# Eight-core graph attention layer with ffn: one row application placed a gelu later, one half tile placed in the bridge

## The chip, the cores and the metric

One Trainium2 chip, all 8 cores. Each core computes 8 of the 64 graphs and talks to no other core. The time is the device time of the slowest core in microseconds. On a core, TensorE (PE, with its weight loads PEld), VectorE (DVE), ScalarE (ACT), GpSimd (POOL) and SyncE (SP, which issues the DMAs here) run their own instruction streams and wait for each other through semaphores.

## The reference

x is 64 graphs of 128 nodes by 512 features in fp32, adj a 0/1 matrix of 128 x 128 for each. Cut to what matters:

```python
h = jnp.maximum(_layernorm(x), 0.0)
eq, nk, nv = _lin(h, n2e_q), _lin(h, n2e_k), _lin(h, n2e_v)
edge = _ln(_attn(eq, nk, nv, adj.T) + h, norm1)          # 8 heads of 64
nq, ek, ev = _lin(h, e2n_q), _lin(edge, e2n_k), _lin(edge, e2n_v)
node = _ln(h + _attn(nq, ek, ev, adj), norm2)
y = _ln(node + _lin(_gelu(_lin(node, ffn_w1)), ffn_w2), norm3)   # 512 -> 2048 -> 512
out = x + y
```

Masked scores are -inf before the softmax.

## The kernel before

A core has two groups of 4 graphs (512 rows). A group goes through layer 0 (node to edge attention), a bridge (projections of the edge rows), and layer 1 (edge to node attention); after both groups comes one ffn of 32 tiles (16 for each group). Products are made in parts: each fp32 operand is split into a rounded high part and a remainder, and a product is three matmuls (high·high, high·low, low·high).

Everything is ordered by one list of steps written out by hand: `attention_steps(g)` and `ffn_steps()`. Each engine walks through the same list and picks the steps that are its own, so its place in the list is the order on the engine. There is no scheduler. What is needed to read the steps:

- A layer has 8 units, two for each graph (even and odd heads). For a unit: `scores` (PE, L1058, both units of a graph at once), `shift` (DVE: masks and subtracts the peak, L889 and L893), `exp` (ACT, L747), `pt` (PE transposes the probabilities, L1067), `pt_evac` (ACT copies them out, L736), `av` (PE multiplies by the values, L1080), `norm` (DVE: reciprocal L901, scaling L907), `add_h` (POOL adds h, L632).
- When a graph's two units are done, `ln_row` makes its layer norm factors (DVE statistics L802 and L804, then POOL L593, L595, L597), and `apply` (ACT, L753) writes the normalised rows. `turn` (PE, L983) transposes them, `turned` (ACT L692, then DVE L820 and L822) stores them as moving operand for the next projections.
- `half` is half a projection tile: 6 matmuls of 512 columns (L1014). Two halves make a tile, then `evac` takes it out of its bank (ACT L712, or DVE L845 for the v and ev tiles). Halves are laid between the attention steps so that PE has work while a softmax runs. `L0_HALVES` says how many halves each of the 8 units of layer 0 gets, between `pt` of the unit before and its `av`. What is left of the layer's 14 halves goes ahead of the 16 halves of the bridge, in one queue.
- `prep` takes the ffn weights, 32 pieces of 256 KB: a load into one of two row buffers (SP, L556; the load of piece i+2 waits for `prep_lo` of piece i), `prep_hi` (ACT, L769), `prep_lo` (DVE, L925). Pieces 22 to 31 are prepared in ffn tiles 0 to 9.
- Ffn tile f: `gelu` (ACT, L776 for the first 8, whose up projections were made in layer 1), `split` (DVE, L932 and L934, waits for `down` of tile f-2), `down` (PE, 12 matmuls, L1023, waits for the split).

Graph b of run 2g+layer has `apply(run, b)`. In group 1 the last two are `apply(2, 3)` (layer 0, in the bridge) and `apply(3, 3)` (layer 1, which falls into the ffn). The rows of `apply(3, 3)` are read by a transpose in ffn tile 12.

Of the kernel before, what the change touches and what calls it, by code (L numbers as in the profile page):

```python
# [79 lines left out]
TILE_NO = {tile: n for n, tile in enumerate(TILES)}  # L80

SCORE_ORDER = tuple((j, par) for j in range(HU) for par in range(2))
L0_HALVES = (2, 1, 2, 1, 2, 1, 2, 1)
L1_HALVES = (3, 2, 2, 2, 2, 2, 2, 3)
PREP_L1 = (0, 1, 2, 1, 2, 2, 0, 2)
FFN_PREPS = PREPS - 12 - sum(PREP_L1)
# [3 lines left out]
def attention_steps(g):  # L90

    out = []

    def turn(*what):
        out.extend([("turn",) + what, ("turned",) + what])

    first, last = g == 0, g == GROUPS - 1
    halves = []
    prep_no = [0, 0]

    def tiles(kinds, gg=g):
        for kind, m in kinds:
            n = TILE_NO[(kind, gg, m)]
            halves.extend([(n, 0), (n, 1)])

    def half(count):
        for n, part in halves[:count]:
            out.append(("half", n, part))
            if part == 1:
                out.append(("evac", n))  # L110
        del halves[:count]

    def finish(unit):
        out.extend([("pt", unit), ("pt_evac", unit)])

    def values(unit):
        out.extend([("av", unit), ("norm", unit), ("add_h", unit)])

    def prep(count):
        for _ in range(count):  # L120
            out.append(("prep_hi", prep_no[0]))
            prep_no[0] += 1

    def prep_lo():
        while prep_no[1] < prep_no[0]:
            out.extend([("prep_lo", prep_no[1]), ("prep_load", prep_no[1] + 2)])
            prep_no[1] += 1

    for u in range(UNITS):
        layer, v = divmod(u, LAYER_UNITS)  # L130
        unit = g * UNITS + u
        run = 2 * g + layer
        if u == 0:
            tiles(L0_TILES)
        if u == LAYER_UNITS:
            if last:
                tiles([("up", t) for t in range(EARLY_UPS)], 0)
            else:
                tiles(FIRST_TILES, 1)
        if v % 2 == 0:  # L140
            out.append(("scores", unit))
        out.append(("shift", unit))
        if u == 6:
            out.append(("turned", "edge", g, 0))
        prep_lo()
        has_prev = v > 0 or (u == 0 and not first)
        if has_prev:
            finish(unit - 1)
        if v % 2 == 0:
            if v >= 4:  # L150
                out.append(("apply", run, v // 2 - 2))
            elif layer == 0 and not first:
                out.append(("apply", run - 1, v // 2 + 2))
        if v % 2 == 0:
            out.append(("h_again", run, v // 2))
        if first and u in (5, 7):
            out.append(("relu_x", (u - 5) // 2))
        out.append(("exp", unit))
        if v in (3, 5, 7):
            out.append(("ln_row", run, (v - 3) // 2))  # L160
        if u == 1 and not first:
            out.append(("ln_row", run - 1, 3))
        if (last and u == 2) or (first and u == LAYER_UNITS + 2):
            out.append(("mask", run + 1))
        if (first and u == LAYER_UNITS) or (last and u == 0):
            out.append(("load_adj", run + 1))
        if first and u in (2, 4):
            out.append(("ln_x", (u - 2) // 2))
        half(L0_HALVES[v] if layer == 0 else 2 if last else L1_HALVES[v])
        if last:  # L170
            prep(1 if layer == 0 else PREP_L1[v])
        if last and u == 7:
            out.append(("load_early",))
        if has_prev:
            values(unit - 1)
        if u == 0:
            out.append(("load_h", run, 1))
            if first:
                out.extend([("load_x", 0), ("load_x", 1)])
        if v >= 2 and v % 2 == 0:  # L180
            if v // 2 + 1 < GB:
                out.append(("load_h", run, v // 2 + 1))
            elif not (last and layer == 1):
                out.append(("load_h", run + 1, 0))
        if first and layer == 1 and v == 4:
            out.extend([("prep_load", 0), ("prep_load", 1)])
        if first and u == UNITS - 1:
            out.append(("keep_stats",))
        if layer == 0 and v in (5, 7):
            out.append(("turn", "edge", g, v // 2 - 2))  # L190
        if u == LAYER_UNITS - 1:

            tiles(BRIDGE_TILES)
            other = ("h", 1) if first else ("n2", 0)

            def load_x(b):
                if first:
                    out.append(("load_x", b))

            def next_x(step, b):  # L200
                if first:
                    out.append((step, b))

            out.append(("turned", "edge", g, 1))
            half(1)
            finish(unit)
            out.append(("apply", run, 2))
            half(2)
            values(unit)
            out.extend([("load_h", run + 1, 1), ("turn", "edge", g, 2), ("ln_row", run, 3), ("turned", "edge", g, 2)])  # L210
            if first:
                out.extend([("turn",) + other + (0,), ("turn",) + other + (1,)])
            load_x(2)
            load_x(3)
            prep_lo()
            half(2)
            out.append(("apply", run, 3))
            half(1)
            out.append(("turn", "edge", g, 3))
            if last:  # L220
                out.extend([("turn",) + other + (0,), ("turn",) + other + (1,)])
            out.append(("turned", "edge", g, 3))
            if last:
                prep(2)
            half(3)
            out.extend([("turned",) + other + (0,), ("turned",) + other + (1,)])
            prep_lo()
            next_x("ln_x", 2)
            next_x("ln_x", 3)
            half(2)  # L230
            next_x("relu_x", 2)
            next_x("relu_x", 3)
            if last:
                turn(*other, 2)
            half(2)
            if first:
                turn(*other, 2)
            if last:
                turn(*other, 3)
            half(2)  # L240
            if first:
                turn(*other, 3)
            else:
                prep(2)
            half(3)
    if last:
        prep_lo()

        tiles([("up", EARLY_UPS), ("up", EARLY_UPS + 1)], 0)
        for i, (n, part) in enumerate(halves):  # L250
            if i == 1:
                finish(unit)
                out.append(("apply", run, 2))
            elif i == 2:
                values(unit)
            out.append(("half", n, part))
    assert last or not halves
    return out


def ffn_steps():

    out = []
    for f in range(GROUPS * FT):
        g, t = divmod(f, FT)
# [12 lines left out]
            out.append(("down", f))  # L278
        if f == 0:
            out.append(("ln_row", 3, 3))  # L280
        if f == 1:
            out.append(("apply", 3, 3))
        if f < FFN_PREPS:
            i = f + PREPS - FFN_PREPS
# [24 lines left out]
def program_steps():  # L309
    out = []  # L310
    for g in range(GROUPS):
        out.extend(attention_steps(g))
    preps = [s[1] for s in out if s[0] == "prep_hi"]
    assert preps == list(range(PREPS - FFN_PREPS))
    return out + ffn_steps()
# [864 lines left out]
```

## Time and profile before

| | us |
|---|---|
| median of 3 runs | 406.09 (405.07 to 406.11) |
| the profiled execution | 406.05 |
| its span, slowest core (core 6) | 404.1 |
| spans of the 8 cores | 402.0 to 404.1 |
| PE busy on core 6 | 390.0 |

The profiled execution's time is 1.95 us above its longest span, and next to the median of the runs. Times in the trace are from the start of the span of core 6. A timeline row gives the start, the duration, the engine, the line, the instruction with what it writes and reads, and in brackets how long the engine had been idle and who ended that. Matmuls are pipelined: a matmul of 512 columns is shown with about 0.39 us, but the next starts some 0.23 us after it, so what PE loses at a place is read from start to start, not from the idle time.

### The profile page before, as it was taken

To read this page: it belongs to the slowest core of one execution; us is meant where nothing else is said; L and a number is where in the kernel's file an instruction comes from. 1 tells how busy PE (TensorE), PEld (TensorE's weight loads), DVE (VectorE), ACT (ScalarE), POOL (GpSimd) and SP (SyncE) were. 2 spreads that over 40 slices of the span, in tenths; PEclk is the share of its full clock that TensorE was granted. 3 is DMA by queue.
4 is the path that set the end of the run, shared out by engine and by line. 5 is a ranking of instruction groups with operands and counts; after the bars stand their busy time and mean duration, and the time that the engine had idled before them with its cause. 6 is when DMAs were issued, how large, how long until landed. Compare 5 with 4: busy or idle time off the path is not lost. (4 is left out here: it accounts for less than half of the span.)

```text
span 404.1 us, 6060 instructions; the slowest of 8 cores (402.0 to 404.1 us)
## 1 busy us (share of the span) xinstructions
PE 390.0 (97%) x2132; PEld 327.3 (81%) x2132; DVE 234.1 (58%) x624; ACT 175.4 (43%) x312; POOL 101.0 (25%) x151
## 2 busy tenths in 40 slices
PE   8699999999999999999999999999999999999993
PEld 8478888878888888887888888788888888888882
DVE  3726777561455478965457765763892766322266
ACT  3437456735244557766735676532420111111032
POOL 3310033321022222231002322001970128900002
PEclk9999999999999999999999999999999999999997
DMA  8985001130003134261113412326300014000002
GB/s 189 317 247 185 2 27 28 28 105 0 2 26 94 63 106 107 81 188 47 54 52 93 115 57 78 105 78 131 105 0 0 28 52 114 18 0 0 2 0 104
DMA packets 18317, 30.55 MB, mean 76 GB/s; under 512 B 2032, under 2 KB 4080, under 8 KB 18288
## 3 DMA queue, kind: packets, MB, share of 16 engines
q1 hardware_dynamic: 18288, 30.18, 26.2%
q8 instruction: 17, 0.28, 0.3%
q14 instruction: 12, 0.10, 0.1%
HBM read 27.03 MB, written 3.15 MB: 75 GB/s over the span
## 5 line engine op out<-in xcount | busy, mean ns | idle before, releaser
L632 POOL TENSOR_TENSOR row<-row,h_row 128x256 f32<-128x256 f32 x32 | 23.9, 747 | 133.2 <-DVE row L907 133.2
L780 ACT ACTIVATE proj_k<-bank,bias_up 128x512 f32<-128x512 f32 x24 | 16.6, 691 | 79.6 <-PE bank L1014 79.6
L1014 PE MATMUL bank<-hT_hi,w_q_hi 128*128 128x512 f32 x96 | 39.6, 413 | 2.2 <-DVE w_q_lo L828 1.9
L1014 PE MATMUL bank<-hT_hi,w_q_lo 128*128 128x512 f32 x96 | 37.7, 392 | 0.0
L1014 PE MATMUL bank<-hT_lo,w_q_hi 128*128 128x512 f32 x96 | 37.4, 390 | 0.0
L932 DVE CAST act_hi<-proj_k 128x512 fp32r<-128x512 f32 x24 | 14.8, 617 | 36.7 <-PE bank L1023 36.1
L736 ACT ACTIVATE probT<-bank 128x512 f32<-128x512 f32 x32 | 19.1, 597 | 29.9 <-PE bank L1067 29.7
L889 DVE CUSTOM_DVE_ANT_0 prob<-bank,mask 128x128 f32<-128x128 f32 x128 | 29.4, 285 | 4.3 <-PE bank L1058 4.3
L747 ACT ACTIVATE prob<-prob 128x512 f32<-128x512 f32 x32 | 20.0, 626 | 22.9 <-DVE prob L893 22.9
L901 DVE RECIPROCAL recip<-bank 128x4 f32<-128x4 f32 x32 | 5.6, 176 | 34.6 <-PE bank L1080 34.4
L893 DVE TENSOR_TENSOR prob<-prob,peak 128x512 f32<-128x512 f32 x32 | 23.8, 745 | 1.1
L1014 PEld LDWEIGHTS bank<-hT_hi,w_q_hi 128*128 128x128 f32 x96 | 18.1, 188 | 6.5 <-issue 2.3
L934 DVE TENSOR_TENSOR act_lo<-proj_k,act_hi 128x512 fp32r<-128x512 f32 x24 | 22.5, 936 | 0.8
L1014 PEld LDWEIGHTS bank<-hT_hi,w_q_lo 128*128 128x128 f32 x96 | 18.0, 188 | 4.1
L1067 PE MATMUL bank<-ident,prob 128*128 128x128 f32 x128 | 20.1, 280 | 0.9 <-ACT prob L747 0.9
L1014 PEld LDWEIGHTS bank<-hT_lo,w_q_hi 128*128 128x128 f32 x96 | 18.1, 189 | 3.1
L1014 PE MATMUL bank<-hT_hi,w_k_hi 128*128 128x512 f32 x48 | 19.4, 404 | 0.0
L1014 PE MATMUL bank<-hT_hi,w_k_lo 128*128 128x512 f32 x48 | 18.8, 391 | 0.0
L1014 PE MATMUL bank<-hT_lo,w_k_hi 128*128 128x512 f32 x48 | 18.7, 389 | 0.0
L1080 PEld LDWEIGHTS bank<-val_v,probT 128*128 128x128 f32 x128 | 16.7, 191 | 1.3
L1080 PEld LDWEIGHTS bank<-val_ev,probT 128*128 128x128 f32 x128 | 16.7, 191 | 1.3
L1067 PEld LDWEIGHTS bank<-ident,prob 128*128 128x128 f32 x128 | 14.5, 145 | 3.6 <-ACT prob L747 1.2
(196 smaller groups left out, 1033.7 us busy)
## 6 DMA issues: line engine op xcount, KB each, us to landing
x_row<-in_ffn_w SPq DMA_DIRECT2D x32, 256.0 KB, 2.8
h_row<-in_x SPq DMA_DIRECT2D x18, 256.0 KB, 2.9
val_v<-in_x SPq DMA_DIRECT2D x8, 256.0 KB, 3.9
x_row<-in_x SPq DMA_DIRECT2D x6, 256.0 KB, 3.7
proj_q<-in_w_v SPq DMA_DIRECT2D x4, 256.0 KB, 7.4
proj_ek<-in_w_q SPq DMA_DIRECT2D x1, 1024.0 KB, 12.5
val_ev<-in_w_k SPq DMA_DIRECT2D x1, 1024.0 KB, 13.6
proj_q<-in_w_q SPq DMA_DIRECT2D x1, 1024.0 KB, 10.9
```

What stands on the lines that cost most here:

```text
L632: nc.gpsimd.tensor_tensor(dst, dst, parity_heads(h_row[b % 2][:, :], par), ALU.add).then_inc(s_add, 1)
L736: nc.scalar.activation(probT[:, :], ps_probT[:, :], ACT.Copy).then_inc(s_pt_evac, 1)
L747: nc.scalar.activation(prob[unit % 2][:, :], prob[unit % 2][:, :], ACT.Exp, scale=SCALE).then_inc(s_exp, 1)
L780: nc.scalar.activation(act_f(f), ps_tile[n % 2][:, :], ACT.Gelu, bias=bias_up[:, t:t + 1]).then_inc(s_gelu, 1)
L889: masked = nc.vector.tensor_tensor_reduce(dst[:, j, :], src[:, j, :], mask[layer][:, v // 2, :], 1.0, LOWEST, ALU.add, ALU.max, peak[:, un ...
L893: nc.vector.tensor_tensor(dst, dst, peak[:, unit % 2, :].unsqueeze(2).broadcast_to([P, HU, P]), ALU.subtract).then_inc(s_shift, 1)
L901: nc.vector.reciprocal(recip[:, par, :], src[:, :, HD]).then_inc(s_recip, 1)
L932: nc.vector.tensor_copy(hi, act_f(f)).then_inc(s_act_hi, 1)
L934: nc.vector.tensor_tensor(lo, act_f(f), hi.bitcast(F32), ALU.subtract).then_inc(s_act, 1)
L1014: last = nc.tensor.matmul(ps_tile[n % 2][:, :], lhsT, rhs, start=(k == 0 and i == 0), stop=(k == KT - 1 and i == 2))
L1067: last = nc.tensor.transpose(ps_probT[:, j * P:(j + 1) * P], prob[unit % 2][:, j * P:(j + 1) * P], ident[:, :])
L1080: last = nc.tensor.matmul(ps_av[par][:, j * HV:(j + 1) * HV], probT[:, j * P:(j + 1) * P], (val_ev if layer else val_v)[:, b, 2 * j + par, ...
```

## The change

```diff
-L0_HALVES = (2, 1, 2, 1, 2, 1, 2, 1)
+L0_HALVES = ((2, 1, 2, 1, 2, 1, 2, 1), (2, 1, 2, 1, 2, 1, 1, 1))
...
-        half(L0_HALVES[v] if layer == 0 else 2 if last else L1_HALVES[v])
+        half(L0_HALVES[g][v] if layer == 0 else 2 if last else L1_HALVES[v])
...
             out.append(("apply", run, 3))
-            half(1)
+            half(2 if last else 1)
             out.append(("turn", "edge", g, 3))
...
-            half(3)
+            half(len(halves))
...
-        if f == 1:
+        if f == 2:
             out.append(("apply", 3, 3))
```

**The half tile.** In group 1, unit 22 (v = 6 of layer 0) has one half instead of two. The queue of halves is unchanged, so each later half moves up by one place, and the bridge has one more, ahead of the transposes of graph 3 (`turn edge 1 3`). Group 0 is unchanged.

On PE at unit 22, where `w_v` is the v tile of graph 3, `w_q2` the q2 projection, L1080 the `av` of unit 21 and L1067 the `pt` of unit 22:

```order
 L1014 MATMUL bank3<-w_v_lo,hT_hi 128x512
 L1014 MATMUL bank3<-w_v_hi,hT_lo 128x512
-L1014 MATMUL bank2<-hT_hi,w_q2_hi 128x512
-L1014 MATMUL bank2<-hT_lo,w_q2_hi 128x512
-L1014 MATMUL bank2<-hT_hi,w_q2_lo 128x512
-L1014 MATMUL bank2<-hT_hi,w_q2_hi 128x512
-L1014 MATMUL bank2<-hT_lo,w_q2_hi 128x512
-L1014 MATMUL bank2<-hT_hi,w_q2_lo 128x512
 L1080 MATMUL bank5<-val_v,probT 128x65 x4
 L1067 MATMUL bank6<-ident,prob0 128x128 x4
```

Six matmuls ahead of `av` of unit 21 and `pt` of unit 22 are gone from there.

On PE in the bridge, where L1080 is the `av` of unit 23 (the last of layer 0) and the L983 after it the transposes of graph 2:

```order
+L1080 MATMUL bank5<-val_v,probT 128x65 x4
+L983 MATMUL bank7<-ident,row2 128x128 x4
 L1014 MATMUL bank2<-w_ev_hi,eT_hi 128x512
 L1014 MATMUL bank2<-w_ev_lo,eT_hi 128x512
```

```order
 L1014 MATMUL bank2<-w_ev_lo,eT_hi 128x512
 L1014 MATMUL bank2<-w_ev_hi,eT_lo 128x512
-L1080 MATMUL bank5<-val_v,probT 128x65 x4
-L983 MATMUL bank7<-ident,row2 128x128 x4
```

The `av` of unit 23 now stands ahead of both halves of the first ev tile instead of between them, so four halves instead of three stand between it and the transposes of graph 3. On ACT the evacuation of one q2 tile (L712) moves from ahead of a `prep_hi` and a `turned` to behind them.

**The application.** On ACT in ffn tiles 0 to 3, where L776 is the gelu, L769 the `prep_hi` of a weight piece and L753 `apply(3, 3)`:

```order
 L776 ACTIVATE proj_k<-proj_k 128x512
-L753 ACTIVATE row3<-row3,ln_row 128x512
 L769 ACTIVATE w_ev_hi<-x_row1 128x512
 L776 ACTIVATE proj_k<-proj_k 128x512
+L753 ACTIVATE row3<-row3,ln_row 128x512
 L769 ACTIVATE eT_hi<-x_row0 128x512
 L776 ACTIVATE proj_k<-proj_k 128x512
```

The `prep_hi` of piece 23 and the gelu of tile 2 now stand ahead of it, the `prep_hi` of piece 24 and the gelu of tile 3 behind it. DVE, POOL and SP have the same order as before.

## Rows read from the trace of the kernel before

**Rows 1.** The page: busy time, share of the span and instructions of each engine.

```profile
PE 390.0 (97%) x2132; PEld 327.3 (81%) x2132; DVE 234.1 (58%) x624; ACT 175.4 (43%) x312; POOL 101.0 (25%) x151
```

**Rows 2.** Waits of PE: for whom, us in total, times, longest.

```profile
PE bank L1067 <- ACT prob L747: 0.9, 2, 0.5
PE bank L1023 <- DVE act_lo L934: 0.8, 1, 0.8
PE bank L983 <- ACT row L753: 0.7, 1, 0.7
```

**Rows 3.** Timeline of PE in the bridge of group 1, at the transposes of graph 3.

```profile
183.10 0.39 PE L1014 MATMUL bank<-w_ev_hi,eT_lo 128*128 128x512 f32 x1
...
184.23 0.66 PE L983 MATMUL bank<-ident,row 128*128 128x128 f32 x4 [0.75 <-ACT row L753]
```

**Rows 4.** Timeline, all engines: from the last av to the application of graph 3.

```profile
177.92 1.00 PE L1080 MATMUL bank<-val_v,probT 128*128 128x65 f32 x8
...
180.44 0.69 DVE L802 BATCH_NORM_STATS2 st_row<-row 128x6 f32<-128x512 f32 x1 [0.85 <-POOL row L632]
...
181.90 0.99 POOL L595 TENSOR_TENSOR ln_row<-var_row,neg_half 128x1 f32<-128x1 f32 x1
...
183.36 0.81 ACT L753 ACTIVATE row<-row,ln_row 128x512 f32<-128x512 f32 x1 [2.46 <-POOL ln_row L597]
```

**Rows 5.** Timeline, all engines: units 22 and 23 of layer 0, group 1.

```profile
168.01 0.40 PE L1014 MATMUL bank<-hT_hi,w_q_hi 128*128 128x512 f32 x1
...
168.74 0.62 ACT L747 ACTIVATE prob<-prob 128x512 f32<-128x512 f32 x1
...
169.40 1.00 PE L1080 MATMUL bank<-val_v,probT 128*128 128x65 f32 x8
...
170.23 0.61 PE L1067 MATMUL bank<-ident,prob 128*128 128x128 f32 x4
...
172.88 0.63 ACT L747 ACTIVATE prob<-prob 128x512 f32<-128x512 f32 x1 [1.40 <-DVE prob L893]
...
174.73 0.60 PE L1067 MATMUL bank<-ident,prob 128*128 128x128 f32 x4
```

**Rows 6.** Timeline, all engines: ffn tiles 1 to 3.

```profile
250.52 0.82 ACT L753 ACTIVATE row<-row,ln_row 128x512 f32<-128x512 f32 x1 [3.85 <-POOL ln_row L597]
...
251.76 0.62 ACT L776 ACTIVATE proj_k<-proj_k 128x512 f32<-128x512 f32 x1
...
251.88 0.69 DVE L925 TENSOR_TENSOR w_ev_lo<-x_row,w_ev_hi 128x512 fp32r<-128x512 f32 x1 [2.27 <-ACT w_ev_hi L769]
...
252.50 0.39 PE L1023 MATMUL bank<-w_ek_hi,act_lo 128*128 128x512 f32 x1
...
252.95 0.69 DVE L934 TENSOR_TENSOR act_lo<-proj_k,act_hi 128x512 fp32r<-128x512 f32 x1
...
253.70 0.50 PE L1023 MATMUL bank<-w_ek_hi,act_hi 128*128 128x512 f32 x1 [0.81 <-DVE act_lo L934]
...
254.03 0.39 PE L1023 MATMUL bank<-w_ek_lo,act_hi 128*128 128x512 f32 x1
```

**Rows 7.** Timeline of SP: the issue of the load of weight piece 23.

```profile
243.03 0.33 SPq L556 DMA_DIRECT2D x_row<-in_ffn_w  x1
```

**Rows 8.** The page, DMA issues: count, KB each, median us from issue to landing.

```profile
x_row<-in_ffn_w SPq DMA_DIRECT2D x32, 256.0 KB, 2.8
```

**Rows 9.** Timeline of POOL: the power of the layer norm factors, twice.

```profile
239.36 0.57 POOL L595 TENSOR_TENSOR ln_row<-var_row,neg_half 128x1 f32<-128x1 f32 x1
...
249.01 1.03 POOL L595 TENSOR_TENSOR ln_row<-var_row,neg_half 128x1 f32<-128x1 f32 x1
```

**Rows 10.** Timeline of ACT and DVE: gelu and split of ffn tile 8.

```profile
264.57 0.67 ACT L780 ACTIVATE proj_k<-bank,bias_up 128x512 f32<-128x512 f32 x1
...
267.70 0.43 DVE L932 CAST act_hi<-proj_k 128x512 fp32r<-128x512 f32 x1 [0.96 <-PE bank L1023]
```

**Rows 11.** DMA issues between 155 and 290 us, one of five issued together.

```profile
x_row<-in_norm_g SPq DMA_DIRECT2D x1, 256.0 KB, 6.0
```

## The prediction

> **What bounds the kernel now.** I read the page first: PE is busy 390.0 of 404.1 us, no other engine over 58% [rows 1]. So an edit is worth what it takes from the places where PE waits, and the list of PE's waits comes next. After the first 25 us it has three kinds of entry, 2.4 us together [rows 2]: the transposes of the probabilities wait for the exp (twice), the down product for its split (once), the transposes of normalised rows for the application (once). The last two are the places of the two edits. The timeline around each tells the price. A wait's idle time understates it, since matmuls overlap, so I count from start to start: six matmuls of a half take 1.39 us (168.01 to 169.40, [rows 5]), or 0.23 each.
>
> At the bridge the last matmul ahead of the transposes starts at 183.10, and they start at 184.23 [rows 3]: 1.13 where 0.23 is the pace, so **0.90 us lost**. What they wait for is the end of a chain, av, norm, add_h, statistics, POOL's factors, application: the av of unit 23 starts at 177.92, the application at 183.36 and ends at 184.17 [rows 4]. From start of av to end of application that is 6.25 us, and 0.06 more until PE moves [rows 3, 4].
>
> In the ffn, down of tile 1 starts its last matmul at 252.50, down of tile 2 its first at 253.70 and its second at 254.03 [rows 6]: 1.20 + 0.33 where 2 x 0.23 is the pace, **1.07 us lost**. Its split ends at 253.64, because the gelu of tile 2 starts only at 251.76; ACT had stood idle for 3.85 us until 250.52, at the application in front of it, which waits for POOL's factors [rows 6].
>
> **The application (edit 1).** One ACT instruction of 0.82 us passes a prep_hi and a gelu; nothing is added. Without it ahead, ACT is free at 250.52 - 3.85 = 246.67. The load of piece 23 was issued at 243.03 [rows 7] and lands a median 2.8 later, at 245.8 [rows 8], so prep_hi 23 and gelu 2 can be done by about 247.9 instead of 252.4. DVE has its own order: prep_lo of piece 23, then the split of tile 2. DVE was free at 251.88 - 2.27 = 249.61 [rows 6], so prep_lo ends near 250.3. The split also waits for down of tile 0 to be done, that is the start of down 1, 252.73 - 12 x 0.23 = 249.97, plus a few tenths: it starts at 250.3 and takes 1.15 (252.49 to 253.64). It is ready at 251.5, and down 2 is due at 252.73: the wait goes, with 1.2 us to spare.
>
> What is late next? Behind the application on ACT now stand prep_hi 24 and gelu 3, and behind them prep_lo 24 and split 3 on DVE, for which down 3 waits. The application still starts at 250.5 (POOL's chain is not moved), prep_hi 24 runs at 251.4, gelu 3 until about 252.6, and split 3 is free to start at 252.8, when down 1 is done, and ready at 254.0; down 3 is due at 252.73 + 2.76 = 255.5. 1.5 us to spare. The rows themselves are read only in tile 12. SP's loads go by prep_lo: that of piece 25 goes out some 2 us sooner, none later. Edit 1 is worth **-1.07**; bounds -1.07 and 0.
>
> **The half tile (edit 2).** No instruction is added, six matmuls (1.39 us) move behind the av of unit 23. Two terms. In the bridge, 1.39 us more cover stands between av 23 and the transposes of graph 3, against 0.93 lost, and nothing of the chain between them is longer: the wait goes, with about 0.5 to spare: -0.90. At unit 22 cover is taken away. pt of unit 22 starts at 170.23, its exp ends at 168.74 + 0.62 = 169.36 [rows 5]. Six matmuls earlier pt is due at 168.84; it can start at 169.36 + 0.06 = 169.42. The exp doesn't move, since ACT comes to it from the pt_evac of unit 21, whose transposes stand ahead of the edit. A **new wait of 0.58**. PE runs 0.81 ahead from there on. pt of unit 23 was at 174.73 and is due at 173.92; its exp ends at 173.51 and is held by DVE, which works without a pause there: just in time, 0.4 to spare [rows 5]. av 23 comes at 177.11, the application ends 6.25 later at 183.36, and the transposes are due at 184.23 - 0.90 + 1.39 - 0.81 = 183.91: no wait. Net: -0.90 + 0.58 = **-0.32**. Bounds: -0.90 if exp comes earlier with PE, +0.3 if pt 23 and the chain after it slip as well by what they have to spare. I take -0.32, since each of its terms is read from rows, and the timelines of the other cores show the same leads.
>
> **The sum.** 1.07 + 0.32 = 1.39 us. After both places PE is the bound to the end: after 255 us it has no wait entry. Other work (loads by prep_lo, scores, transposes) hangs on the same steps and comes earlier with it. The profiled execution took 406.05, so 404.66, and the median of the runs is the same to 0.04: **404.7 us**, -0.34%. About 0.3% (1.2 us) is what a measurement of this kernel can tell from no change, and the forecast lies hardly above that.
>
> **A rule against it.** The power of the factors on POOL took 0.57 us at 239.36 and 1.03 at 249.01, beside DVE's splits [rows 9]. The Trainium skill, SBUF — State Buffer, section "SBUF: two separate sides", on the port pair that VectorE and GpSimd share, says that it is an exclusive lock, also for a VectorE instruction with two SBUF inputs against a GpSimd instruction that reads SBUF: the second waits until the first is done. By that rule the trace agrees, and edit 1 puts prep_lo 23 and split 2 on DVE just where POOL makes the last factors. By the rows: POOL's factors later by up to two DVE instructions of 0.69, so the application at 251.9, gelu 3 done at 254.0, and split 3 (with prep_lo 24) ready at 255.3, against 255.5. It would take a third such hold of 0.69 to bring back a wait of 0.5; the rival has a chance below.
>
> **Rivals.**
> A, forecast: both waits go, a wait of 0.6 comes at unit 22. 404.7. Chance 0.64.
> B, edit 2 gives nothing: the cover lost at unit 22 costs as much as the bridge gains (pt 22 waits 0.9 instead of 0.58, or what PE gains is used up in layer 1, where the transposes of the probabilities wait twice for an exp [rows 2], if that exp is held by a weight load and not by PE). For it: every lead at unit 22 is small. Against: the loads are issued behind DVE steps that come earlier too. 406.05 - 1.07 = 405.0. Chance 0.20.
> C, edit 1 gives back half: POOL's factors or gelu 3 slip, and down 3 waits 0.5 in place of down 2. 406.05 - 0.57 - 0.32 = 405.2. Chance 0.05.
> D, neither moves the slowest core: the cores' spans differ by 2.1 us and the waits on exp differ from execution to execution, so the slowest can lose the same again there. 406.0. Chance 0.06.
> E, slower: the chain of weight loads becomes the bound of ffn tiles 2 to 9. Edit 1 sends load 25 out while load 24 is under way, and two in flight at once may land later. Gelu 8 ends at 265.24, its split starts at 267.70 [rows 10]: 2.46 us to spare, so it decides at a landing of 2.8 + 2.46 = 5.3 us. Five loads issued together had one of 6.0 [rows 11]. At 6.0, four rounds of the two buffers x 0.7 = 2.8 us, and the gain of edit 1 is gone: 406.05 - 0.32 + 2.8 = 408.5. Against it: 2.8 is the median of 32, many issued in pairs. Chance 0.05.
>
> **How the numbers follow.** A's own bounds are -1.97 (404.1) to -0.8 (405.3); the three runs before lie within 1.0. The range leaves out E, most of D, and the outer tenths of that spread: 403.8 to 405.8. Faster by over 0.3%: three quarters of A and a fifth of B, 0.52. Slower: E, 0.05. The rest, 0.43, within 0.3%.
>
> **What would show it.** In the profile after: no wait of L1023 for act_lo L934, nor of L983 for the row of L753; a wait of L1067 for prob L747 once more than before, about 0.4 as idle time and 0.6 from start to start, near 169 us; the pt of unit 23 right after it without a wait; ACT's idle time ahead of the last L753 shorter, with gelu 2 ahead of it. A wait at L983 in the bridge, or an L1067 wait near 174, would say that the leads were read wrong; a wait of L1023 near 255 would be C; ACT idle for DMA longer than 2 us in tiles 3 to 9, with L1023 waiting, E.

## The result, and the profile after

| | before | after |
|---|---|---|
| median of 19 runs each | 406.02 us | 405.19 us |
| ratio, with its 95% interval | | 0.997 (0.996 to 0.9979) |
| the profiled execution's longest span | 404.1 us (core 6) | 402.7 us (core 4) |
| spans of the 8 cores | 402.0 to 404.1 | 399.9 to 402.7 |

Six of the changed kernel's 19 runs, and none of the kernel before, fell into a slower state (428.6 to 459.7 us, with a lower clock on the cores of one die) and stand in its median of 405.19, while the ratio leaves them out: the median of the 13 others is 404.60. The ratio says -1.2 us, between -0.9 and -1.6. The forecast was -1.39, or 404.7 us.

The busy times are nearly those of before [rows 1]. The list of PE's waits on the slowest core after answers to [rows 2]:

```profile
PE bank L1014 <- DVE hT_lo L822: 2.8, 1, 2.8
PE bank L1031 <- POOL ident L587: 1.6, 1, 1.6
PE bank L983 <- ACT x_row L669: 1.2, 2, 0.8
PE bank L1014 <- DVE w_q_lo L828: 0.6, 1, 0.6
PE bank L1067 <- ACT prob L747: 0.4, 1, 0.4
```

L1023 no longer waits for act_lo, and L983 no longer for the row of L753. The first four entries belong to the first 25 us. The last is new in its place. In the timeline after, all engines, units 22 and 23 of layer 0 and the bridge (core 4, which runs 1.2 us behind the core shown of before):

```profile
169.18 1.00 PE L1080 MATMUL bank<-val_v,probT 128*128 128x65 f32 x8
...
169.90 0.61 ACT L747 ACTIVATE prob<-prob 128x512 f32<-128x512 f32 x1
...
170.57 0.66 PE L1067 MATMUL bank<-ident,prob 128*128 128x128 f32 x4 [0.39 <-ACT prob L747]
...
175.13 0.60 PE L1067 MATMUL bank<-ident,prob 128*128 128x128 f32 x4
...
178.33 1.00 PE L1080 MATMUL bank<-val_v,probT 128*128 128x65 f32 x8
...
183.78 0.82 ACT L753 ACTIVATE row<-row,ln_row 128x512 f32<-128x512 f32 x1 [2.46 <-POOL ln_row L597]
...
185.09 0.60 PE L983 MATMUL bank<-ident,row 128*128 128x128 f32 x4
```

Unit 22's transposes start 0.06 us after the exp ends, with 0.39 as idle time; from start to start it is 0.66 (the last of the eight matmuls of av starts at 169.91, the transposes at 170.57) where 0.11 is the pace, so 0.55 lost. Unit 23's have no wait. From av 23 to the application are 5.45 us, as before (5.44, [rows 4]), and the transposes of graph 3 stand 0.49 us behind its end instead of stopping for it [rows 3].

The ffn, which answers to [rows 6]:

```profile
246.25 0.62 ACT L769 ACTIVATE w_ev_hi<-x_row 128x512 fp32r<-128x512 f32 x1
...
246.77 0.62 ACT L776 ACTIVATE proj_k<-proj_k 128x512 f32<-128x512 f32 x1
...
248.69 1.03 POOL L595 TENSOR_TENSOR ln_row<-var_row,neg_half 128x1 f32<-128x1 f32 x1
...
249.21 0.69 DVE L925 TENSOR_TENSOR w_ev_lo<-x_row,w_ev_hi 128x512 fp32r<-128x512 f32 x1
...
249.89 0.53 POOL L597 TENSOR_SCALAR ln_row<-mv_row,ln_row 128x1 f32<-128x1 f32 x1 [0.18 <-POOL ln_row L595]
...
249.95 0.43 DVE L932 CAST act_hi<-proj_k 128x512 fp32r<-128x512 f32 x1
...
250.41 0.69 DVE L934 TENSOR_TENSOR act_lo<-proj_k,act_hi 128x512 fp32r<-128x512 f32 x1
250.46 0.81 ACT L753 ACTIVATE row<-row,ln_row 128x512 f32<-128x512 f32 x1 [3.07 <-POOL ln_row L597]
```

Gelu 2 is done at 247.39, the split of tile 2 at 251.10. PE passes there without a pause, from the timeline of PE:

```profile
252.17 0.39 PE L1023 MATMUL bank<-w_ek_hi,act_lo 128*128 128x512 f32 x1
252.40 0.39 PE L1023 MATMUL bank<-w_ek_hi,act_hi 128*128 128x512 f32 x1
252.62 0.39 PE L1023 MATMUL bank<-w_ek_lo,act_hi 128*128 128x512 f32 x1
```

The split had 1.3 us to spare. Cutting the timelines of all eight cores at the same instructions of PE gives the whole account (start to start, us; lowest and highest of the 8 cores):

| stretch of PE | before | after |
|---|---|---|
| start to first scores | 39.4 to 41.4 | 39.4 to 42.5 |
| to pt of unit 21 | 124.8 to 125.0 | 124.8 |
| to the second set of node row transposes (unit 22, bridge) | 19.02 to 19.03 | 18.64 to 18.66 |
| to the first scores of layer 1 | 17.84 to 17.86 | 17.87 to 17.88 |
| to pt of unit 26 | 13.25 to 13.27 | 13.25 |
| to down of tile 0 | 30.1 to 31.7 | 29.8 to 31.8 |
| down of tiles 0 to 3 | 12.04 | 10.91 to 10.95 |
| to the last down | 137.9 | 137.9 |

Edit 2 is worth -0.37 and edit 1 -1.11 on every core; nothing else moves except two stretches that differ from core to core in either kernel, the start (loads) and layer 1 from unit 26 on. I call the third row the bridge stretch, the sixth the layer 1 stretch and the seventh the ffn stretch.

### The profile page after: what moved, and what is told of

It reads as the page before. It is cut to its first block and busy times, and to the rows that moved or that the text cites. A ratio compares the mean times of both kernels' runs of the same rounds, so it can differ in the third digit from the quotient of the medians.

```text
span 402.7 us, 6060 instructions; the slowest of 8 cores (399.9 to 402.7 us)
## 1 busy us (share of the span) xinstructions
PE 389.6 (97%) x2132; PEld 327.7 (81%) x2132; DVE 234.4 (58%) x624; ACT 175.8 (44%) x312; POOL 102.1 (25%) x151
## 3 DMA queue, kind: packets, MB, share of 16 engines
HBM read 27.03 MB, written 3.15 MB: 75 GB/s over the span
## 5 line engine op out<-in xcount | busy, mean ns | idle before, releaser
L932 DVE CAST act_hi<-proj_k 128x512 fp32r<-128x512 f32 x24 | 15.1, 628 | 38.0 <-PE bank L1023 37.4
L1067 PE MATMUL bank<-ident,prob 128*128 128x128 f32 x128 | 20.1, 280 | 0.4 <-ACT prob L747 0.4
L1080 PEld LDWEIGHTS bank<-val_v,probT 128*128 128x128 f32 x128 | 16.7, 191 | 1.3
L1080 PEld LDWEIGHTS bank<-val_ev,probT 128*128 128x128 f32 x128 | 16.7, 191 | 1.3
L1067 PEld LDWEIGHTS bank<-ident,prob 128*128 128x128 f32 x128 | 14.5, 145 | 3.0 <-ACT prob L747 0.5
```

The costliest lines, as they stand in the source:

```text
L932: nc.vector.tensor_copy(hi, act_f(f)).then_inc(s_act_hi, 1)
L1067: last = nc.tensor.transpose(ps_probT[:, j * P:(j + 1) * P], prob[unit % 2][:, j * P:(j + 1) * P], ident[:, :])
L1080: last = nc.tensor.matmul(ps_av[par][:, j * HV:(j + 1) * HV], probT[:, j * P:(j + 1) * P], (val_ev if layer else val_v)[:, b, 2 * j + par, ...
```

## The experiments

Ratios are against runs of the kernel before on the same chip, taken together with them. The first four kernels (each edit alone, the half from unit 23, the exp first in both layers) ran on one chip, the rest on another. A time without a ratio is a single run.

**Each edit alone.** First the application only:

```diff
-        if f == 1:
+        if f == 2:
             out.append(("apply", 3, 3))
```

> Edit 1 alone: the last application behind the gelu of ffn tile 2, the halves as before. Theory: its gain doesn't hang on the other edit. The wait of L1023 for act_lo goes (down of tiles 0 to 3 in 10.9 us as after, 12.04 before), the bridge keeps its wait of L983 for the row, and pt of unit 22 keeps its lead of 0.88 over its exp. Time -1.1 us against before, ratio 0.9973. Rival (both edits only work together, since a PE that comes earlier meets the loads): nothing, within 0.1%.

Measured: 0.9953 (0.9936 to 0.9969). On all cores the ffn stretch is 10.90 to 10.96, the bridge stretch 19.02 to 19.03. So edit 1 stands alone, and nothing of it is lost to loads. The expected ratio of 0.9973 lies outside the interval: the total fell by 1.9 us, where the ffn stretch accounts for 1.1. The mean span of the cores fell by 1.3 us and the longest by 1.8; the rest lies in the stretches that differ from core to core and isn't explained further.

Then the half tile only (the other four places of the change):

> Edit 2 alone: the half tile moved, the application where it was. Theory: the bridge wait goes (-0.90), a wait of about 0.58 comes at pt of unit 22, so -0.3 to -0.4 us, ratio 0.999, and the ffn keeps its wait of 1.1 us for act_lo. Rival (the gain is used up in layer 1 by waits for weight loads): the stretch from pt of unit 21 to the ffn is as long as before, ratio 1.000.

Measured: 0.9981 (0.9967 to 0.9995). Bridge stretch 18.64 to 18.66, ffn stretch 12.03 to 12.06, layer 1 30.1 to 31.7 as before. PE's waits on its slowest core hold both the lost and the kept wait:

```profile
PE bank L1067 <- ACT prob L747: 1.3, 3, 0.5
...
PE bank L1023 <- DVE act_lo L934: 0.8, 1, 0.8
```

The two edits add up to the hundredth in the stretches. In total times they can't be seen to: 0.9953 for the one alone and 0.997 for both overlap in their intervals (the second was taken apart from the first). On a kernel whose slowest core is drawn anew by its loads, the stretches decide, not the medians.

**A half from another unit.**

```diff
-L0_HALVES = ((2, 1, 2, 1, 2, 1, 2, 1), (2, 1, 2, 1, 2, 1, 1, 1))
+L0_HALVES = ((2, 1, 2, 1, 2, 1, 2, 1), (2, 1, 2, 1, 2, 1, 2, 0))
```

> The half moved to the bridge is taken from unit 23 (v = 7) instead of unit 22. Theory (what counts is the lead of the PE step right behind the half): pt of unit 22 keeps its lead of 0.88 and doesn't wait, but av of unit 22 comes 1.39 us earlier and has only 0.58 over its pt_evac, so it waits about 0.85; the bridge wait goes. Net -0.05 against before in the stretch from pt of unit 21 to the transposes of the node rows (19.03 before, 18.65 with the half from unit 22). Rival (any half moved to the bridge is worth the same, as the cover is what is missing there): 18.65 again.

Measured: one run, 403.84 us; bridge stretch 18.99 to 19.00 on all cores, -0.03 against before. The wait stands where the lead was 0.58, in the timeline of this kernel:

```profile
170.49 0.60 ACT L736 ACTIVATE probT<-bank 128x512 f32<-128x512 f32 x1 [1.00 <-PE bank L1067]
...
171.14 1.11 PE L1080 MATMUL bank<-val_v,probT 128*128 128x65 f32 x8 [0.69 <-ACT probT L736]
```

The rival, that any half is worth the same, falls: the bridge gains 0.9 from either half, and the place it comes from takes 0.55 or 0.87 back.

**Two halves.**

```diff
-... (2, 1, 2, 1, 2, 1, 1, 1))
+... (2, 1, 2, 1, 2, 1, 0, 1))
...
-            half(2 if last else 1)
+            half(3 if last else 1)
```

> The changed kernel with both halves of unit 22 moved to the bridge instead of one. Theory (the price is cover less lead, at pt of unit 22): nothing is left to gain in the bridge, and all 1.39 us more show as waits ahead of pt of unit 22, some 0.8 of them already at av of unit 21: the stretch from pt of unit 21 to the transposes of the node rows is 20.04 (18.65 with one half, 19.03 before). Rival (unit 22's exp would come earlier with PE, so that the wait stays near 0.6): 18.7 to 19.

Measured: one run, 410.86 us; bridge stretch 24.8 on seven cores and 23.2 on one, where 20.04 was expected. Up to the pt of unit 22 it goes as expected: that pt starts 3.27 us after the pt of unit 21 on all cores, with one half or with two, so all of the 1.39 us shows as waits, at av 21 and pt 22. A third wait I had missed: av of unit 22 waits for the v tile of graph 3. PE's waits on the slowest core (core 3):

```profile
PE bank L1080 <- DVE val_v L845: 1.4, 1, 1.4
PE bank L1067 <- ACT prob L747: 1.3, 2, 0.8
...
PE bank L1080 <- ACT probT L736: 0.7, 1, 0.7
```

The tile is finished one unit later, and its evacuation now stands on VectorE behind the shift of unit 23, a prep_lo and the statistics of graph 2, which VectorE goes through without a pause. Timeline of VectorE and PE on core 3:

```profile
170.43 0.69 DVE L893 TENSOR_TENSOR prob<-prob,peak 128x512 f32<-128x512 f32 x1
...
171.64 0.68 DVE L802 BATCH_NORM_STATS2 st_row<-row 128x6 f32<-128x512 f32 x1
...
172.53 0.66 DVE L845 TENSOR_TENSOR val_v<-bank,bias_v 128x512 f32<-128x512 f32 x1
...
173.33 1.08 PE L1080 MATMUL bank<-val_v,probT 128*128 128x65 f32 x8 [1.43 <-DVE val_v L845]
```

So av 22 starts 8.30 us after pt 21 on all eight cores, where the changed kernel has 5.15: 3.15 lost, and 20.04 + 3.15 = 23.2, the stretch of core 7. The 1.6 us more of the seven others is the clock. Busy time of each engine by windows of 3 us, with PEclk, the granted clock, third from the end; two windows each of cores 3, 0 and 7:

```profile
168.00:171.00 3.00, 2.70 (x9) 2.31 (x10) 2.93 (x13) 1.37 (x3) 0.73 (x1) 0.54 0.19 60
174.00:177.00 3.00, 3.00 (x15) 2.40 (x15) 1.14 (x4) 1.51 (x4) 0.81 (x2) 0.68 0.67 83
...
168.00:171.00 3.00, 2.04 (x10) 1.44 (x10) 2.93 (x14) 1.20 (x3) 0.74 (x1) 1.00 0.32 87
174.00:177.00 3.00, 3.00 (x13) 2.66 (x13) 0.61 (x2) 1.33 (x4) 0.73 (x1) 0.54 0.81 195
...
168.00:171.00 3.00, 2.63 (x9) 2.24 (x10) 2.93 (x13) 1.43 (x3) 0.73 (x1) 0.59 0.26 81
174.00:177.00 3.00, 3.00 (x21) 2.65 (x21) 1.08 (x4) 1.73 (x5) 0.89 (x2) 1.00 0.70 83
```

After the waits at av 21 and pt 22 (0.69 and 0.82 us as idle time, close together) the granted clock fell from the upper of its two levels (2.4 GHz) to the lower (1.2 GHz) on cores 2, 3 and 7, but not on the five others. Matmuls then start 0.43 us apart instead of 0.23, here on core 3:

```profile
170.07 0.63 PE L1014 MATMUL bank<-w_v_hi,hT_lo 128*128 128x512 f32 x1
170.50 0.63 PE L1014 MATMUL bank<-w_v_hi,hT_hi 128*128 128x512 f32 x1
```

That fall cost nothing, since av 22 starts at 8.30 with it and without it: VectorE sets that time. After the wait at av 22 (1.4 to 1.5 us on cores 2, 3 and 7, 3.0 on the five others) the clock fell on all cores but core 7, and there PE is what the rest waits for: 24.8 against 23.2. Why the same waits end in a fall on one core and not on another stays open. The Trainium skill, TensorE: Matmul & The Clock Gate, section "Part 1: The HAM clock gate", says that the clock follows how busy the engine has been recently. The trace agrees in so far as each fall stands right behind waits, with the 0.54 beside it. The theory's direction holds (cover beyond what is missing is paid in full), its size doesn't.

**The application a place earlier than before.**

```diff
-        if f == 2:
+        if f == 0:
             out.append(("apply", 3, 3))
```

> The changed kernel with the last application in ffn tile 0, one place ahead of where it stood before, so that the gelu of tile 1 stands behind it too. Theory (its wait for POOL's factors holds whatever stands behind it on ScalarE): application at down 0 + 3.3 as before, then prep_hi 22 and gelu 1, prep_lo 22 and split 1, so down 1 starts 6.6 us after down 0 instead of 2.75. The first four down tiles take 14.8 us (12.04 before, 10.93 changed), the time is +3.9 against the changed kernel. Rival (the limit is the splits on VectorE and the row buffers, not the application's place): near 12.

Measured: one run, 408.74 us. The ffn stretch is 13.72 on two cores and 15.1 to 15.35 on the other six. On all of them down of tile 1 waits for its split; on core 6:

```profile
247.32 0.22 POOL L593 TENSOR_SCALAR var_row<-mv_row 128x1 f32<-128x1 f32 x1 [2.06 <-DVE mv_row L804]
...
247.63 0.57 POOL L595 TENSOR_TENSOR ln_row<-var_row,neg_half 128x1 f32<-128x1 f32 x1
...
248.37 0.26 POOL L597 TENSOR_SCALAR ln_row<-mv_row,ln_row 128x1 f32<-128x1 f32 x1 [0.18 <-POOL ln_row L595]
...
248.67 0.81 ACT L753 ACTIVATE row<-row,ln_row 128x512 f32<-128x512 f32 x1 [3.85 <-POOL ln_row L597]
```

```profile
248.94 0.39 PE L1023 MATMUL bank<-w_ek_hi,act_lo 128*128 128x512 f32 x1
251.85 0.53 PE L1023 MATMUL bank<-w_ek_hi,act_hi 128*128 128x512 f32 x1 [2.52 <-DVE act_lo L934]
```

The start-to-start gap is 2.9 us, 2.7 lost, and 0.1 more at the next matmul, where the expectation had 3.85. POOL's three instructions took 1.31 us (247.32 to 248.63) with VectorE idle beside them. In the kernel before, with a prep_lo and a split of VectorE beside the first two, the same three took 2.35 (248.14 to 250.49, the second is in [rows 9]):

```profile
248.14 0.79 POOL L593 TENSOR_SCALAR var_row<-mv_row 128x1 f32<-128x1 f32 x1 [2.06 <-DVE mv_row L804]
...
250.22 0.27 POOL L597 TENSOR_SCALAR ln_row<-mv_row,ln_row 128x1 f32<-128x1 f32 x1 [0.18 <-POOL ln_row L595]
```

So the application came 1 us sooner than I had set it. Where the clock stays full the stretch is 13.72, 2.8 above the 10.93 of the changed kernel. On the six others the granted clock fell after this wait: 0.53 for the window from 252 to 255 on core 6, while core 2, one of the two, has 1.00 in every window around the same idle time of 2.5 us. The rival, near 12, falls: what stands behind the application does pay.

**The exp ahead of application and relu.** What still stops PE in group 1 after the change is pt waiting for exp, at unit 22 and, on most cores, at units 28 and 30 of layer 1. There ScalarE waits for a weight load, and then four instructions stand in a row, of which PE's next step needs the last. Timeline of ScalarE in the changed kernel, core 1:

```profile
222.39 0.63 ACT L769 ACTIVATE w_q_hi<-x_row 128x512 fp32r<-128x512 f32 x1 [3.59 <-DMA x_row<-in_ffn_w]
222.93 0.58 ACT L736 ACTIVATE probT<-bank 128x512 f32<-128x512 f32 x1
223.40 0.80 ACT L753 ACTIVATE row<-row,ln_row 128x512 f32<-128x512 f32 x1
224.11 0.80 ACT L742 ACTIVATE h_row<-h_row,ln_cur 128x512 f32<-128x512 f32 x1
224.81 0.61 ACT L747 ACTIVATE prob<-prob 128x512 f32<-128x512 f32 x1
```

```diff
         if has_prev:
             finish(unit - 1)
+        if last:
+            out.append(("exp", unit))
...
-        out.append(("exp", unit))
+        if not last:
+            out.append(("exp", unit))
```

> The changed kernel with one more move on ScalarE, group 1 only: the exp of a unit ahead of the application and of the relu of h, instead of behind both. Theory: what still stops PE in group 1 is ScalarE's order, since an exp stands behind two instructions of 0.8 us that nobody needs soon. Then pt of unit 22 waits about 0.3 instead of 0.55, and the waits of pt for exp in layer 1 (units 28 and 30, 0.3 to 1.0 us each on most cores) go, though ScalarE still waits as long for its weight loads there: -0.5 to -1.5 us against the changed kernel, ratio 0.994 to 0.996 against before. Rival (the weight load itself is the bound of layer 1, and the wait only moves to av or the next scores): the stretch of layer 1 keeps its length, only 0.3 us from unit 22, ratio 0.9963.

Measured: 0.9961 (0.9941 to 0.9982). The layer 1 stretch shrank to 29.6 to 30.3 (29.8 to 31.8 with the change alone), no pt there waits more than 0.1 for its exp, and the wait at pt 22 is down to 0.1 as idle time. But the stretch to pt 21 grew from 124.8 to 125.5 and the bridge stretch from 18.65 to 19.01. Layer 0 pays for it at av: application and relu now stand ahead of pt_evac. Waits of PE on its slowest core (lines are 3 higher in this kernel):

```profile
PE bank L1083 <- ACT probT L739: 0.8, 2, 0.4
```

The theory holds in layer 1, where the order on ScalarE was the cause and the rival's equal length didn't come, and fails in layer 0, where pt_evac has little to spare (0.58 at unit 22 in the kernel before). The total lies just outside the theory's 0.994 to 0.996 and next to the rival's 0.9963, but not for the rival's reason. So the move was made in layer 1 alone:

```diff
-        if last:
+        if last and layer == 1:
             out.append(("exp", unit))
...
-        if not last:
+        if not (last and layer == 1):
             out.append(("exp", unit))
```

> The changed kernel with the exp ahead of the application and of the relu of h in layer 1 of group 1 only. With the move in both layers, the stretch from pt of unit 26 to the ffn shrank to 29.9 us on the median core (30.5 in the changed kernel), and layer 0 gave 1.05 us back, because a pt_evac then stands behind the application and the relu. Theory: layer 1 alone keeps the gain and costs nothing: layer 0 and bridge as in the changed kernel (124.8 and 18.65), 29.9 to the ffn with cores closer together; -0.6 to -1.4 us against the changed kernel, ratio 0.994 against before. Rival (layer 1's stretch got short only because PE reached it later): 30.5 again and no gain over the changed kernel.

Measured: 0.9948 (0.993 to 0.9965). Stretches 124.8, 18.65, and in layer 1 29.60 to 29.62 on seven cores, 29.87 on the eighth: the spread of 2 us is gone, and the rival's 30.5 didn't come. ScalarE still waits for the loads, as its waits in this kernel show (core 1, us, times, longest), but the application and the relu of h no longer stand between them and the exp:

```profile
ACT w_q_hi L772 <- DMA x_row<-in_ffn_w: 2.6, 2, 2.1
...
ACT w_ek_hi L772 <- DMA x_row<-in_ffn_w: 2.2, 2, 2.0
```

**The changed kernel again,** beside that one:

> The changed kernel again, beside the version with the exp first in layer 1, for the comparison of the two. Expected 0.9965 to 0.997 against before; the stretches of layer 0, bridge and ffn to the hundredth as in its first profile (18.65 and 10.93).

Measured: 0.9992 (0.9976 to 1.0009), with the same bridge stretch (18.64 to 18.66) and, on the cores of full clock, the same ffn stretch (10.90 to 10.96). The expected ratio lies outside the interval: the total doesn't confirm the gain here, the stretches do. In this profile cores 0 to 3, one die, had a mean granted clock of 0.985 to 0.991, and from down of tile 4 to the last down they took 139.2 to 140.0 instead of 137.9. Their clock was granted at 0.81 for some microseconds at a time, with PE at work throughout, as in this window of core 2:

```profile
256.00:263.00 7.00, 7.00 (x28) 5.85 (x27) 4.20 (x8) 2.36 (x4) 0.00 (x0) 0.81 0.28 80
```

The clocks and spans of the other runs say the same. Over the runs behind the ratio, that die had a mean granted clock of 0.994 with the kernel before and 0.992 with the changed one, and its cores' spans fell by 0.7 us on average; the other die had 0.996 with both, and there they fell by 1.3. So the gain is there on the die of full clock. Why the clock of the first die is lower with the changed kernel stays open. The version with the exp first in layer 1 is 1.8 us below the changed kernel here, more than the 0.6 to 1.4 expected, with some 0.7 of noise on either ratio.

**One relu behind its exp as well.** On top of the exp first in layer 1:

```diff
+        late_h = last and u == 6
-        if v % 2 == 0:
+        if v % 2 == 0 and not late_h:
             out.append(("h_again", run, v // 2))
...
             out.append(("exp", unit))
+        if late_h:
+            out.append(("h_again", run, v // 2))
```

> The version with the exp first in layer 1, and one relu of h (0.8 us, unit 22 of layer 0) moved behind the exp of unit 22 as well. Theory: that exp then starts when the shift on VectorE ends, 0.28 us sooner, so the wait that the moved half brought at pt of unit 22 halves: the stretch from pt of unit 21 to the transposes of the node rows is 18.4 (18.65), and pt_evac of unit 22 keeps 0.1 to 0.3 of its lead. Rival (it is paid back at av of unit 22, as where application and relu both went behind, 19.01): 18.65 or more. The time: 0.1 to 0.3 us under the version with the exp first in layer 1 alone, too little to be told apart; against before 0.994.

Measured: 0.9945 (0.9928 to 0.9962), bridge stretch 18.42 to 18.45, as expected; the wait of pt 22 is down to

```profile
PE bank L1073 <- ACT prob L753: 0.2, 1, 0.2
```

(lines are 6 higher here). Its ratio is the lowest of all, but not told apart from the 0.9948 of the version that it builds on.

> The changed kernel a third time, beside the fastest version. Expected against before 0.9965, stretches of bridge and ffn at 18.65 and 10.93 where the granted clock is full, and about 0.9 to 1.2 us slower than the version beside it.

Measured: 0.9974 (0.9959 to 0.999) beside 0.9945, so 1.2 us above that version, as expected; bridge stretch 18.64 to 18.66, ffn stretch 10.91 to 10.96 on the die of full clock. On that die the spans fell by 1.5 us against the kernel before, on the other by 0.9. Three comparisons of the changed kernel gave 0.997, 0.9992 and 0.9974.

## Why the prediction was right

- **What bounds the kernel.** Right: two waits of PE were priced from start to start, and the stretches changed by nearly that, with only the start and layer 1 varying as they do in either kernel.
- **Edit 1, -1.07.** Measured -1.11 (12.04 to 10.93) on all cores, with and without edit 2. The working holds row by row: gelu 2 done half a microsecond before the 247.9 I gave (PE, and all with it, is 0.3 earlier here), split 2 ready 1.3 us ahead, where 1.2 was said. Nothing late came after it: split 3 was ready 1.3 us ahead of down 3, where 1.5 was said, so rival C didn't happen.
- **Edit 2, -0.32.** Measured -0.37. The wait at pt 22 is 0.55, not 0.58; pt 23 has 0.46 to spare (0.4 said), the transposes of graph 3 have 0.49 (0.5 said). The 0.93 lost that this step of the working sets against the cover is a slip for its own 0.90, and the sum uses the 0.90. In the kernel before pt 22 has 0.88 over its exp on all eight cores. The mechanism of rival B, a cost at unit 22 as large as the gain, is what the half from unit 23 does (0.87 back for 0.90).
- **The port pair rule.** POOL's instructions do take longer beside VectorE's, as the rule says, though no run separates the port from another reason. In this change it was small: on seven cores POOL's last factor took 0.51 to 0.54 us instead of 0.27, beside the cast of split 2, and the application started 0.26 later against down 0 (3.55 us behind its first matmul, 3.29 before); on core 5 neither moved, with the same gain. It cost none of the time to spare: gelu 3 was done at 252.32 and prep_lo 24 at 252.51, and split 3 started at 252.67, when down 1 was done. The largest effect is in the run with the application early: 1.31 us for the three instructions with VectorE idle, 2.35 beside its work.
- **Rivals D and E.** Layer 1 ran 29.8 to 31.8 us on the cores against 30.1 to 31.7: as wide as before, and neither used up the gain in the first comparison. In the second one the total moved by 0.08% only, as D has it; there the granted clock of one die took a part of the gain back, which D doesn't name. No load became the bound in the ffn: the 137.9 us from tile 4 on are the same.
- **The size.** 1.39 forecast, 1.48 in the stretches, 1.2 (0.9 to 1.6) in the ratio of the runs, which is just about the bound of 0.3%. Both medians, 404.60 and 405.19, lie inside the range. That the first is within 0.1 of the 404.7 is in part luck, since the total of this same kernel came out at 0.997, 0.9992 and 0.9974.

What failed were steps of the expectations: two halves (the v tile's evacuation, which moved behind other work of VectorE, 3.15 us, and the clock, 1.6), the application in tile 0 (POOL's pace taken from a row where VectorE was at work), the exp first in both layers (I looked at who no longer waits, not at what then stands ahead of pt_evac), and two totals that came out outside their intervals though the stretches held (edit 1 alone, and the changed kernel again).

## What to carry to other kernels

Where one engine is busy to 97%, list the lead of each of its steps over what it waits for, and price a move of work as cover gained minus lead short: 1.39 us of cover was worth 0.90 where it went, and cost 0.55 where the lead was 0.88, 0.87 where it was 0.58. An instruction that waits long for a slow neighbour belongs behind everything on its engine that is needed soon, and one that nobody needs soon belongs behind the one that the bound engine awaits. A moved half also moves what hangs on it: look where the evacuation of its tile then stands on its own engine. When an edit is worth less than the draw of the slowest core, cut the traces of all cores at the same instructions and compare the stretches.

## What the runs showed of the hardware

- The granted clock of TensorE can fall to its lower level after waits that look harmless. After waits of 0.69 and 0.82 us close together it fell on three cores of eight (0.52 to 0.59 in a 3 us window), after one wait of 2.5 us on six of eight, and after one of 3.0 behind two short ones on all five that had it. Single waits of up to 0.8 us (before) did nothing.
- Such a fall cost 1.6 us where PE was what the rest waited for (24.8 against 23.2, and 15.3 against 13.72), and nothing where VectorE set the next step (8.30 us on all cores).
- On one die of one chip the clock was also granted at 0.81 for some microseconds at a time while PE was at work throughout, which made 139.2 to 140.0 us out of 137.9.
- The same three small instructions of POOL took 1.31 us with VectorE idle and 2.35 us beside its splits, so a duration read from one row holds only with the same neighbours.
